# All up products of the MLP's first group placed inside the end of the attention phase, two of them in projection banks

## The chip, the cores and the metric

The kernel runs on one core of a Trainium2 chip. The metric is the device time of one execution in microseconds, taken as the median of three runs. The core has five engines that run their own instruction lists and meet at semaphores: TensorE (PE in the profile, with its weight loads as PEld), VectorE (DVE), ScalarE (ACT), GpSimd (POOL) and SyncE (SP), which issues DMAs.

## The reference

The kernel computes two layers over 64 graphs of 128 nodes and 256 features, `x` with an adjacency matrix for each graph. Layer 0 is a graph transformer, and the change stands where its attention ends and its MLP begins:

```python
nx = _ln(x, ln1_g, ln1_b)
q, k, v = heads(nx @ wq + bq), heads(nx @ wk + bk), heads(nx @ wv + bv)   # 8 heads of 32
attn = softmax(q @ k.T / sqrt(32) + bias(adj))
x1 = x + (attn @ v) @ wo + bo
n2 = _ln(x1, ln2_g, ln2_b)
x = x1 + gelu(n2 @ w1 + b1) @ w2 + b2          # w1 is 256 x 1024, w2 is 1024 x 256
```

Layer 1 (the hop phase) is a second attention with other weights, whose value product is repeated four times with a share of the start value added, then a residual and a norm. It is not touched.

## The kernel before

**Staging.** The 64 graphs are cut into 16 groups of 4 graphs. Three phases follow one another, each a block with one instruction list per engine: `attention_phase` for groups 0 to 15, `mlp_phase` for groups 0 to 15, `hop_phase`. Activations of all groups stay on the chip in `acts`. Float32 products are made of three products of split values (high with high, low with high, high with low), so an engine that makes an operand has to "split" it: a cast to the high part and a subtraction for the low part.

**Attention.** The order on each engine is written out by hand in a loop over periods `t`; in one period the group `t` is at its scores and the group `t - 1` at its value products. For each group PE makes, in order, eight transposes of probabilities (`transpose_probs`, units 0 to 7, line 479; unit `u` goes to PSUM bank `u % 4`), eight value products (`weigh`, line 492, bank 6) and two output products (`output`, line 518, bank 7, one for each pair of graphs). ACT makes the exponentials (line 684) and copies each transposed unit to SBUF (`copy_probs`, line 694). POOL multiplies probabilities by the inverse sums (line 393). DVE masks scores (line 786), inverts the sums (line 813), splits the result of the value products (`take_attention`, lines 842 and 845, once for each graph) and adds the output product to `acts` (`add_output`, line 854). Units 4 to 7 of a group need the exponentials of its slots 4 to 7, which ACT makes last.

**The MLP.** For each group, 512 rows: eight up products (`mlp_up`, line 182, six matmuls of 512 columns each; chunk `m` to bank `m % 4`), a GELU for each on ACT (line 1101, to one of four `hid` buffers), the split of each on DVE (`split_hidden`, lines 1121 and 1123), and eight down products on PE (line 1071, 12 matmuls of 256 columns each) that accumulate in banks 6 and 7. A down product waits for its split, a split for the down product that last used its buffer (`down_done`), a GELU for the split that last used its buffer. From group 1 on, up product `m` stands next to down product `m - 2`. In the middle of a group DVE makes the norm statistics of the next group and its normalised values; PE transposes them (`mlp_transpose`, line 174) into `tr`, the two projection banks 4 and 5; ACT copies and DVE subtracts (`mlp_split_high`, `split_low`), and the next group's up products can start. POOL adds the bias `b2` to a group (line 1041) once its values are normalised. In group 0 DVE also splits three weights of the hop phase (`refill_weight`), loaded by SP once the last `add_output` is done.

**Where the two phases meet.** The loop over periods runs one period past the last group. Its up products 0 and 1 of MLP group 0 stand between the transposes and the last value products of group 15, up products 2 and 3 behind all value products; 4 to 7 stand in the MLP phase, each ahead of a down product. GELUs and splits of group 0 stand in the MLP phase's block, behind all attention work of ACT and DVE.

Of the kernel before, what the change touches and what calls it, by code (L numbers as in the profile page):

```python
# [41 lines left out]
def graph_transformer(nc, x, adj, vec_cols, vec_rows, wq, wk, wv, wo, w1, w2, hwq, hwk, hwv, out):  # L42
# [23 lines left out]
    with outer:  # L66
# [67 lines left out]
        up_ready = sem("up_ready")  # L134
        down_done = sem("down_done")
# [7 lines left out]
        tr = bank[4:6]  # L143

# [33 lines left out]
        def mlp_up(g, m):  # L178

            todo = [(k, w, a) for k in range(KH) for w, a in products(w1_s, xnT)]  # L180
            for n, (k, w, a) in enumerate(todo):
                last = nc.tensor.matmul(bank[m % RING][:, :], w[:, k, m * 128:(m + 1) * 128],  # L182
                                        a[:, k, :], start=(n == 0), stop=(n == len(todo) - 1))
            last.then_inc(up_ready, 1)
# [65 lines left out]
        def attention_phase():  # L250
            s = ExitStack()
            with s:
# [182 lines left out]
                def _(pe):  # L435
# [32 lines left out]
                    def transpose_probs(g, unit):  # L468
# [99 lines left out]
                    for t in PERIODS:  # L568
# [16 lines left out]
                        if t == GROUPS + 1:  # L585
                            pe.wait_ge(pt_copied, GROUPS * SLOTS - 1)
                            mlp_up(0, 2)
                        if t == GROUPS + 1:
                            pe.wait_ge(pt_copied, GROUPS * SLOTS - 0)
                            mlp_up(0, 3)  # L590
# [19 lines left out]
                        if t == GROUPS + 0:  # L610
                            pe.wait_ge(mlp_split, KH + MC)
                            pe.wait_ge(m_lo_ready, 2)
                            pe.wait_ge(pt_copied, GROUPS * SLOTS - 3)
                            mlp_up(0, 0)
                        if t == GROUPS + 0:
                            pe.wait_ge(pt_copied, GROUPS * SLOTS - 2)
                            mlp_up(0, 1)
# [26 lines left out]
                        if 0 <= t < GROUPS:  # L644
                            transpose_probs(t, 2)

                @block.scalar
                def _(act):
# [53 lines left out]
                    for t in PERIODS:  # L702
# [34 lines left out]
                        if 0 <= t < GROUPS:  # L737
                            copy_probs(t, 4)
                        if 0 <= t < GROUPS:
# [3 lines left out]
                        if 0 <= t < GROUPS:  # L743
                            copy_probs(t, 6)
                        if 1 <= t + 2 < GROUPS:
                            project(t + 2, 1)
                        if t + 2 == GROUPS:
                            act.wait_ge(proj_ready, GROUPS * 8)
                            mlp_split_high(act, 0)

                @block.vector
                def _(dve):
# [162 lines left out]
                    for t in PERIODS:  # L915
# [83 lines left out]


        def mlp_phase():
            s = ExitStack()
            with s:
# [11 lines left out]
                gelu_done = sem("gelu_done")  # L1015
# [3 lines left out]
                def run(engine, group):  # L1019
                    group(0, prev=False, nxt=True)  # L1020
# [16 lines left out]
                def _(pool):  # L1037
# [7 lines left out]

                    run(pool, group)

                @block.tensor
                def _(pe):
                    hop_transpose = pe_project(pe, tr, group_x(0), xnT, None, h_proj_ready)[0]  # L1050

                    def up_chunk(g, m, early):
                        if m == 0:
                            pe.wait_ge(m_lo_ready, g * 2 + 2)
                        if not early:
                            pe.wait_ge(gelu_done, g * MC + m - RING + 1)
                        mlp_up(g, m)

                    def down_chunk(g, m, early):
# [17 lines left out]
                    def group(g, prev, nxt):  # L1077
                        for m in range(MC):
                            if prev or m >= RING:
                                up_chunk(g, m, early=not prev and m < RING)  # L1080
                            if m >= 2:
                                down_chunk(g, m - 2, early=not prev)
# [6 lines left out]
                        for m in (MC - 2, MC - 1):  # L1089
                            down_chunk(g, m, early=False)  # L1090

                    run(pe, group)

                @block.scalar
                def _(act):
                    def group(g, prev, nxt):
                        for m in range(MC):
                            act.wait_ge(up_ready, g * MC + m + 1)
                            if prev or m >= RING:
                                act.wait_ge(hid_split, g * MC + m - RING + 1)  # L1100
                            nc.scalar.activation(hid[m % RING][:, :], bank[m % RING][:, :], ACT.Gelu,  # L1101
                                                 bias=b1_folded[:, m:m + 1]).then_inc(gelu_done, 1)
# [8 lines left out]
                    act.wait_ge(resid_ready, GROUPS)  # L1111
                    run(act, group)

                @block.vector
                def _(dve):
                    def split_hidden(g, m, early):
# [9 lines left out]
                    def group(g, prev, nxt):  # L1126
                        for m in range(MC):
                            if prev and m == 0:
                                mlp_add_down(dve, g - 1)
                            split_hidden(g, m, early=not prev and m < RING)  # L1130
                            if not prev and m >= MC - 3:
                                refill_weight(m - (MC - 3))
# [20 lines left out]
                    dve.wait_ge(a_scores_ready, GROUPS * 2)  # L1153
                    run(dve, group)
# [917 lines left out]
```

## Time and profile before

| what | value |
|---|---|
| median of 3 runs | 1219.44 us (1218.2 to 1221.09) |
| the profiled execution | 1218.69 us, of which the trace's span is 1216.9 us |
| PE busy | 1184.4 us (97% of the span) |
| DVE, ACT, POOL busy | 1002.6, 817.3, 638.8 us |
| first down product of the MLP starts | 388.8 us after the span's start |
| last down product of the MLP starts | about 759 us |

A busy time is the sum over an engine's instructions. The profile's rows give, for an instruction or a merged run of equal ones, the start from the beginning of the span, the busy time, the engine, the source line, the operation with the tile it writes and those it reads, the count, and in square brackets how long the engine stood idle before it and which instruction of which engine ended that.

### The profile page before, as it was taken

The numbers are of one execution on the slowest core, as the hardware profiler recorded it, in microseconds if no ns is written. First come the engines' busy times: TensorE is split into PE (matmuls) and PEld (weight loads), VectorE is DVE, ScalarE is ACT, GpSimd is POOL, SyncE is SP. The second block draws the span as 40 slices with busy tenths as digits, with TensorE's granted clock in tenths as the row PEclk, the third lists the DMA queues.
The fourth block names the chain that finished last, engine by engine and source line by source line (L and its number), as shares of the span: only waits on it lengthen the run. The fifth ranks groups of instructions, "written<-read, shape, count | busy, mean of one in ns | idle before, by whom it ended". The sixth has DMA issues, their size and how long they took to land. (4 is left out here: it accounts for less than half of the span.)

```text
span 1216.9 us, 36975 instructions
## 1 busy us (share of the span) xinstructions
PE 1184.4 (97%) x13418; PEld 1029.2 (85%) x13418; DVE 1002.6 (82%) x3878; ACT 817.3 (67%) x2791; POOL 638.8 (52%) x553
## 2 busy tenths in 40 slices
PE   9999999999997999999999999899999999999986
PEld 8788888888876999999999999688888888888875
DVE  7899989898874867766776775589999999999997
ACT  3799898998994223222222222689899899888984
POOL 6778878778763211211121120366776666667673
PEclk9899999999999999999999999899999999999999
DMA  5110110100001000000000000000010011000001
GB/s 184 47 54 28 35 46 28 54 28 28 27 2 45 1 1 0 0 0 0 0 0 0 0 0 9 10 11 29 29 37 29 28 42 33 29 29 28 29 20 46
DMA packets 15324, 31.79 MB, mean 26 GB/s; under 512 B 1600, under 2 KB 4672, under 8 KB 15168
## 3 DMA queue, kind: packets, MB, share of 16 engines
q1 hardware_dynamic: 12480, 25.96, 6.4%
q10 hardware_dynamic: 2688, 3.81, 0.9%
q8 instruction: 90, 1.47, 0.5%
q14 instruction: 66, 0.54, 0.1%
HBM read 21.38 MB, written 8.39 MB: 24 GB/s over the span
## 5 line engine op out<-in xcount | busy, mean ns | idle before, releaser
L1101 ACT ACTIVATE hid<-bank,b_folded 128x512 f32<-128x512 f32 x128 | 88.3, 691 | 252.5 <-PE bank L182 252.5
L1302 POOL TENSOR_TENSOR h_probs<-h_probs,shares 128x512 f32<-128x512 f32 x128 | 132.8, 1043 | 168.3 <-DVE shares L1805 168.1
L684 ACT ACTIVATE probs<-probs,least 128x128 f32<-128x128 f32 x512 | 198.5, 397 | 13.8 <-DVE least L786 11.3
L1638 ACT ACTIVATE h_probs<-h_probs,h_least 128x128 f32<-128x128 f32 x512 | 198.4, 398 | 3.5 <-DVE h_least L1793 3.2
L393 POOL TENSOR_TENSOR probs<-probs,a_shares 128x512 f32<-128x512 f32 x128 | 131.6, 1042 | 74.2 <-DVE a_shares L813 71.9
L1071 PE MATMUL bank<-w_hi,hid_hi 128*128 128x256 f32 x512 | 146.4, 286 | 1.8 <-DVE hid_lo L1123 1.8
L1121 DVE CAST hid_hi<-hid 128x512 fp32r<-128x512 f32 x128 | 85.0, 664 | 73.7 <-ACT hid L1101 73.7
L1071 PE MATMUL bank<-w_hi,hid_lo 128*128 128x256 f32 x512 | 145.6, 284 | 0.0
L1071 PE MATMUL bank<-w_lo,hid_hi 128*128 128x256 f32 x512 | 145.4, 284 | 0.0
L156 POOL TENSOR_SCALAR var_eps<-moments 128x4 f32<-128x4 f32 x16 | 3.7, 229 | 240.9 <-DVE moments L151 240.9
L1793 DVE CUSTOM_DVE_ANT_0 h_probs<-bank,fill 128x128 f32<-128x128 f32 x512 | 117.5, 285 | 9.8 <-DVE bank L1779 3.5
L1429 PE MATMUL bank<-h_probsT,z 128*32 128x128 f32 x3968 | 122.4, 274 | 1.9 <-DVE z L1819 1.9
L786 DVE CUSTOM_DVE_ANT_0 probs<-bank,bias 128x128 f32<-128x128 f32 x512 | 116.3, 284 | 9.5 <-PE bank L243 4.8
L1429 PEld LDWEIGHTS bank<-h_probsT,z 128*32 128x32 f32 x3968 | 104.2, 110 | 12.1 <-issue 4.9
L1071 PEld LDWEIGHTS bank<-w_hi,hid_hi 128*128 128x128 f32 x512 | 98.5, 192 | 6.1 <-DVE hid_lo L1123 2.0
L1071 PEld LDWEIGHTS bank<-w_lo,hid_hi 128*128 128x128 f32 x512 | 98.5, 192 | 3.7
L1638 ACT ACTIVATION_READ_ACCUMULATOR h_probs<-h_probs,h_least 128x1 f32 x512 | 101.6, 198 | 0.0
L182 PE MATMUL bank<-xnT_hi,w_hi 128*128 128x512 f32 x256 | 101.1, 395 | 0.0
L182 PE MATMUL bank<-xnT_hi,w_lo 128*128 128x512 f32 x256 | 100.8, 394 | 0.0
L684 ACT ACTIVATION_READ_ACCUMULATOR probs<-probs,least 128x1 f32 x512 | 100.6, 196 | 0.0
L182 PE MATMUL bank<-xnT_lo,w_hi 128*128 128x512 f32 x256 | 99.6, 389 | 0.0
L1071 PEld LDWEIGHTS bank<-w_hi,hid_lo 128*128 128x128 f32 x512 | 98.5, 192 | 0.0
(154 smaller groups left out, 3527.2 us busy)
## 6 DMA issues: line engine op xcount, KB each, us to landing
xin<-x_in SPq DMA_DIRECT2D x16, 512.0 KB, 3.6
out<-y SPq DMA_DIRECT2D x31, 256.0 KB, 2.1
adj_sb<-adj_in SPq DMA_DIRECT2D x16, 256.0 KB, 3.9
h_adj_sb<-adj_in SPq DMA_DIRECT2D x16, 256.0 KB, 3.1
acts<-w ACTq DMA_DIRECT2D x2, 1024.0 KB, 11.1
rows<-vec_rows ACTq DMA_DIRECT2D x1, 640.0 KB, 6.4
acts<-wq ACTq DMA_DIRECT2D x1, 256.0 KB, 4.7
acts<-wk ACTq DMA_DIRECT2D x1, 256.0 KB, 5.0
```

Source lines behind the costliest of these rows:

```text
L156: nc.gpsimd.tensor_scalar(var_eps[:, :], moments[:, :, 1], EPS, None, ALU.add)\
L182: last = nc.tensor.matmul(bank[m % RING][:, :], w[:, k, m * 128:(m + 1) * 128], a[:, k, :], start=(n == 0), stop=(n == len(todo) - 1))
L393: nc.gpsimd.tensor_tensor(part, part, shares[slot % 2][:, :, :].unsqueeze(3) .broadcast_to([128, PAIR, KH, N]), ALU.mult).then_inc(normali ...
L684: last = nc.scalar.activation(probs[pair][:, j, h, :], probs[pair][:, j, h, :], ACT.Exp, scale=-1.0, bias=least[pair][:, j, h:h + 1], accu ...
L786: last = nc.vector.tensor_tensor_reduce(out=probs[pair][:, j, h, :], in0=score_bank[r][:, (2 * j + half) * N:(2 * j + half + 1) * N], in1= ...
L1071: last = nc.tensor.matmul(acc[j // 2][:, (j % 2) * F:(j % 2 + 1) * F], a[:, j * N:(j + 1) * N], w[:, m, :], start=(m == 0 and n == 0 and j ...
L1101: nc.scalar.activation(hid[m % RING][:, :], bank[m % RING][:, :], ACT.Gelu, bias=b1_folded[:, m:m + 1]).then_inc(gelu_done, 1)
L1121: nc.vector.tensor_copy(hid_hi[r][:, :], hid[r][:, :]).then_inc(hid_hi_ready, 1)
L1302: nc.gpsimd.tensor_tensor(part, part, shares[slot % 2][:, :, :].unsqueeze(3) .broadcast_to([128, PAIR, KH, N]), ALU.mult).then_inc(normali ...
L1429: product = nc.tensor.matmul(to[D * c:D * (c + 1), (2 * j + half) * N:(2 * j + half + 1) * N], z_[:, j, h * D:(h + 1) * D], probsT[pair][: ...
L1638: last = nc.scalar.activation(probs[pair][:, j, h, :], probs[pair][:, j, h, :], ACT.Exp, scale=-1.0, bias=least[pair][:, j * H + h:j * H + ...
L1793: last = nc.vector.tensor_tensor_reduce(out=probs[pair][:, j, h, :], in0=score_bank[r][:, q * N:(q + 1) * N], in1=fill[g % 2][:, PAIR * pa ...
```

## The change

All eight up products of MLP group 0 now stand in the attention's list of PE. The loop over periods ends one period earlier, and what its last period did for group 15 is written out by hand. Up products 0 and 1 go to `tr`, the projection banks 4 and 5, instead of banks 0 and 1, and stand ahead of the transposes of group 15; 2 and 3 stand ahead of transposes 4 to 7; 4 behind value products 4 and 5; 5 between the two output products; 6 and 7 behind the last one. In the MLP phase PE has only the eight down products of group 0. ACT makes the first four GELUs ahead of its last four copies of transposed probabilities, and enters the MLP phase's block ahead of them. DVE does so too: the last three `take_attention` and three `add_output` now stand in its MLP list, among the splits of the hidden values and the statistics and normalised values of group 1. Transposes 6 and 7 of group 15 gain a wait for GELUs 2 and 3, since up products 2 and 3 fill their banks.

```diff
-        def mlp_up(g, m):
+        def mlp_up(g, m, to=None):
+            to = bank[m % RING] if to is None else to
...
                         if (g, pair) == (GROUPS - 1, 1):
                             pe.wait_ge(pt_copied, g * SLOTS + unit - 3)
+                            if unit % 4 >= 2:
+                                pe.wait_ge(gelu_done, unit % 4 + 1)
...
-                    for t in PERIODS:
+                    for t in range(-1, GROUPS):
...
+                        if t + 1 == GROUPS:
+                            pe.wait_ge(mlp_split, KH + MC)
+                            pe.wait_ge(m_lo_ready, 2)
+                            mlp_up(0, 0, tr[0])
+                            mlp_up(0, 1, tr[1])
...
+                    last = GROUPS - 1
+                    weigh(last, 0)
+                    transpose_probs(last, 3)
+                    weigh(last, 1)
+                    output(last - 1, 1)
+                    weigh(last, 2)
+                    weigh(last, 3)
+                    for m in (2, 3):
+                        pe.wait_ge(pt_copied, last * SLOTS + m + 1)
+                        mlp_up(0, m)
+                    for unit in range(4, 8):
+                        transpose_probs(last, unit)
...
                     act.wait_ge(resid_ready, GROUPS)
+                    for m in range(RING):
+                        gelu(0, m, tr[m] if m < 2 else None, early=True)
+                    for unit in range(4, 8):
+                        copy_probs(GROUPS - 1, unit)
+                    for m in range(RING, MC):
+                        gelu(0, m)
...
+                    add_output(last - 1, 1)
+                    take_attention(last, 1)
+                    for m in range(3):
+                        split_hidden(0, m, early=True)
+                    take_attention(last, 2)
+                    mlp_norm_stats(dve, 1)
+                    take_attention(last, 3)
+                    add_output(last, 0)
+                    split_hidden(0, 3, early=True)
+                    dve.wait_ge(m_t_ready, 2)
+                    mlp_normalise(dve, 1)
+                    add_output(last, 1)
```

The order on ACT at the end of the attention, first before, then with the change (`probsT` is a copied unit, `hid` a GELU's result, the lines of the change are shifted):

```order
L694 ACTIVATE probsT0<-bank0 128x512
L694 ACTIVATE probsT1<-bank1 128x512
L694 ACTIVATE probsT2<-bank2 128x512
L694 ACTIVATE probsT3<-bank3 128x512
L1094 UNCONDITIONAL_BRANCH
L1101 ACT_TABLE_LOAD
L1101 ACTIVATE hid0<-bank0,b1_folded 128x512
L1101 ACTIVATE hid1<-bank1,b1_folded 128x512
L1101 ACTIVATE hid2<-bank2,b1_folded 128x512
L1101 ACTIVATE hid3<-bank3,b1_folded 128x512
```

The same place on ACT with the change, from the last exponentials on:

```order
L708 ACTIVATE probs1,sums1<-probs1,least1 128x128 x4
L1124 UNCONDITIONAL_BRANCH
L1132 ACT_TABLE_LOAD
L1132 ACTIVATE hid0<-bank4,b1_folded 128x512
L1132 ACTIVATE hid1<-bank5,b1_folded 128x512
L1132 ACTIVATE hid2<-bank2,b1_folded 128x512
L1132 ACTIVATE hid3<-bank3,b1_folded 128x512
L718 ACTIVATE probsT0<-bank0 128x512
L718 ACTIVATE probsT1<-bank1 128x512
L718 ACTIVATE probsT2<-bank2 128x512
L718 ACTIVATE probsT3<-bank3 128x512
L1132 ACTIVATE hid0<-bank0,b1_folded 128x512
```

The branch into the MLP block, the table load and four GELUs moved ahead of the four copies, and there is still one table load.

On DVE, before, from the last `take_attention` but two (`attT`) to the first split of a hidden value (`hid_hi`, `hid_lo`); `acts<-bank7` is `add_output`:

```order
L842 CAST attT0_hi<-bank6 128x256
L845 TENSOR_TENSOR attT0_lo<-bank6,attT0_hi 128x256
L854 TENSOR_TENSOR acts<-bank7,acts 128x512
L842 CAST attT1_hi<-bank6 128x256
L845 TENSOR_TENSOR attT1_lo<-bank6,attT1_hi 128x256
L854 TENSOR_TENSOR acts<-bank7,acts 128x512
L842 CAST attT1_hi<-bank6 128x256
L845 TENSOR_TENSOR attT1_lo<-bank6,attT1_hi 128x256
L854 TENSOR_TENSOR acts<-bank7,acts 128x512
L1114 UNCONDITIONAL_BRANCH
L1121 CAST hid_hi0<-hid0 128x512
L1123 TENSOR_TENSOR hid_lo0<-hid0,hid_hi0 128x512
```

On DVE with the change, from the branch on:

```order
L1156 UNCONDITIONAL_BRANCH
L880 TENSOR_TENSOR acts<-bank7,acts 128x512
L868 CAST attT0_hi<-bank6 128x256
L871 TENSOR_TENSOR attT0_lo<-bank6,attT0_hi 128x256
L1163 CAST hid_hi0<-hid0 128x512
L1165 TENSOR_TENSOR hid_lo0<-hid0,hid_hi0 128x512
L1163 CAST hid_hi1<-hid1 128x512
L1165 TENSOR_TENSOR hid_lo1<-hid1,hid_hi1 128x512
L1163 CAST hid_hi2<-hid2 128x512
L1165 TENSOR_TENSOR hid_lo2<-hid2,hid_hi2 128x512
L868 CAST attT1_hi<-bank6 128x256
L871 TENSOR_TENSOR attT1_lo<-bank6,attT1_hi 128x256
```

Three splits of hidden values now stand ahead of the `take_attention` of graph 2, on which the value products of graph 3 wait.

On PE with the change, around transposes 4 to 7 of group 15 (`bank<-ident,probs1`), between the up products into banks 3 and 0:

```order
L186 MATMUL bank3<-xnT_hi,w1_lo 128x512
L186 MATMUL bank3<-xnT_lo,w1_hi 128x512
L485 MATMUL bank0<-ident,probs1 128x128 x4
L485 MATMUL bank1<-ident,probs1 128x128 x4
L485 MATMUL bank2<-ident,probs1 128x128 x4
L485 MATMUL bank3<-ident,probs1 128x128 x4
L498 MATMUL bank6<-probsT0,v1 32x128 x4
L498 MATMUL bank6<-probsT1,v1 32x128 x4
L186 MATMUL bank0<-xnT_hi,w1_hi 128x512
```

Before, the three transposes 4 to 6 follow an output product directly, and the first up product follows transpose 7.

## Rows read from the trace of the kernel before

**Rows 1.** Windows, 409 to 755 us: length, busy time (instructions) by engine, clock, DMA.
```profile
409.00:755.00 346.00, 346.00 (x2244) 315.92 (x2243) 238.49 (x465) 98.15 (x148) 59.33 (x44) 1.00 0.00 1
```

**Rows 2.** Timeline of PE, from the last value products of group 14 to the first down product.
```profile
363.44 0.64 PE L492 MATMUL bank<-probsT,v 128*32 128x128 f32 x16
...
366.51 1.09 PE L479 MATMUL bank<-ident,probs 128*128 128x128 f32 x8 [2.43 <-POOL probs L393]
...
369.58 0.43 PE L492 MATMUL bank<-probsT,v 128*32 128x128 f32 x8
371.10 0.64 PE L492 MATMUL bank<-probsT,v 128*32 128x128 f32 x16 [1.10 <-DVE attT_lo L845]
...
374.81 1.53 PE L479 MATMUL bank<-ident,probs 128*128 128x128 f32 x12 [1.44 <-POOL probs L393]
...
377.04 0.48 PE L182 MATMUL bank<-xnT_hi,w_hi 128*128 128x512 f32 x1
...
379.97 0.42 PE L492 MATMUL bank<-probsT,v 128*32 128x128 f32 x8
380.32 0.39 PE L518 MATMUL bank<-wo_hi,attT_hi 128*128 128x256 f32 x1
...
381.95 0.65 PE L492 MATMUL bank<-probsT,v 128*32 128x128 f32 x16
...
388.81 0.39 PE L1071 MATMUL bank<-w_hi,hid_hi 128*128 128x256 f32 x1 [1.84 <-DVE hid_lo L1123]
```

**Rows 3.** Timeline of PE, group 0 of the MLP to the first up product of group 1.
```profile
393.28 0.39 PE L182 MATMUL bank<-xnT_hi,w_hi 128*128 128x512 f32 x1
...
397.47 0.28 PE L1071 MATMUL bank<-w_hi,hid_hi 128*128 128x256 f32 x1
...
398.90 0.40 PE L182 MATMUL bank<-xnT_hi,w_hi 128*128 128x512 f32 x1
...
404.54 1.04 PE L174 MATMUL bank<-ident,xn 128*128 128x128 f32 x8
...
408.29 0.49 PE L182 MATMUL bank<-xnT_hi,w_hi 128*128 128x512 f32 x1
```

**Rows 4.** Windows, 390 to 392 us, columns as in Rows 1.
```profile
390.00:392.00 2.00, 2.00 (x11) 2.00 (x11) 1.97 (x6) 0.00 (x0) 0.00 (x0) 0.50 0.95 309
```

**Rows 5.** Timeline of ACT, from the last exponential to the first two GELUs.
```profile
373.17 0.19 ACT L684 ACTIVATION_READ_ACCUMULATOR probs<-probs,least 128x1 f32 x1
...
378.76 1.28 ACT L1101 ACT_TABLE_LOAD   x1 [0.84 <-PE bank L182]
380.05 1.27 ACT L1101 ACTIVATE hid<-bank,b_folded 128x512 f32<-128x512 f32 x2
```

**Rows 6.** Timeline of DVE, from the last inversion of sums into group 0.
```profile
373.55 0.39 DVE L842 CAST attT_hi<-bank 128x256 fp32r<-128x256 f32 x1
...
374.32 0.68 DVE L854 TENSOR_TENSOR acts<-bank,acts 128x512 f32<-128x512 f32 x1
...
387.01 0.69 DVE L854 TENSOR_TENSOR acts<-bank,acts 128x512 f32<-128x512 f32 x1 [3.46 <-PE bank L518]
387.62 0.42 DVE L1121 CAST hid_hi<-hid 128x512 fp32r<-128x512 f32 x1
...
388.67 0.42 DVE L1121 CAST hid_hi<-hid 128x512 fp32r<-128x512 f32 x1
...
390.80 1.40 DVE L147 BATCH_NORM_STATS2 stats<-acts 128x6 f32<-128x256 f32 x4
...
398.39 2.52 DVE L1121 CAST hid_hi<-hid 128x512 fp32r<-128x512 f32 x1 [0.36 <-ACT hid L1101]
```

**Rows 7.** Timeline of POOL, the additions of `b2` to groups 0 and 1.
```profile
374.71 2.38 POOL L1041 TENSOR_TENSOR acts<-acts,rows 128x1024 f32<-128x1024 f32 x1
...
398.23 2.40 POOL L1041 TENSOR_TENSOR acts<-acts,rows 128x1024 f32 x1 [3.57 <-DVE xn L165]
```

**Rows 8.** DMA view, 380 to 400 us: the first hop weight, size, time to landing.
```profile
raw<-hwq SPq DMA_DIRECT2D x1, 256.0 KB, 4.7
```

More of the change, by code:

```diff
@@ L645, in _ @@
                             transpose_probs(t, 2)
+                    last = GROUPS - 1
[10 more added lines that the diff above has]
+                        transpose_probs(last, unit)
+                    weigh(last, 4)
+                    weigh(last, 5)
+                    pe.wait_ge(pt_copied, last * SLOTS + 5)
+                    mlp_up(0, 4)
+                    weigh(last, 6)
+                    weigh(last, 7)
+                    output(last, 0)
+                    pe.wait_ge(pt_copied, last * SLOTS + 6)
+                    mlp_up(0, 5)
+                    output(last, 1)
+                    for m in (6, 7):
+                        pe.wait_ge(pt_copied, last * SLOTS + m + 1)
+                        pe.wait_ge(gelu_done, m - RING + 1)
+                        mlp_up(0, m)
                 @block.scalar
@@ L700, in _ @@
                         project(0, chunk)
-                    for t in PERIODS:
+                    for t in range(-1, GROUPS):
                         if 0 <= t - 1 < GROUPS:
@@ L913, in _ @@
                     normalise(1)
-                    for t in PERIODS:
+                    for t in range(-1, GROUPS):
                         if t == 0:
@@ L1044, in group @@
                             mlp_root(pool, g + 1)
+                    group(0, prev=False, nxt=True)
                     run(pool, group)
@@ L1078, in group @@
                         for m in range(MC):
-                            if prev or m >= RING:
-                                up_chunk(g, m, early=not prev and m < RING)
+                            up_chunk(g, m)
                             if m >= 2:
-                                down_chunk(g, m - 2, early=not prev)
+                                down_chunk(g, m - 2)
                         if nxt:
@@ L1089, in group @@
                         for m in (MC - 2, MC - 1):
-                            down_chunk(g, m, early=False)
+                            down_chunk(g, m)
+                    for m in range(MC - 2):
+                        down_chunk(0, m, early=True)
+                    mlp_transpose(pe, 1)
+                    for m in (MC - 2, MC - 1):
+                        down_chunk(0, m, early=True)
                     run(pe, group)
@@ L1095, in _, with gelu @@
                 def _(act):
+                    copy_probs = att_end["copy_probs"]
+                    def gelu(g, m, of=None, early=False):
+                        act.wait_ge(up_ready, g * MC + m + 1)
+                        if not early:
+                            act.wait_ge(hid_split, g * MC + m - RING + 1)
+                        nc.scalar.activation(hid[m % RING][:, :], (bank[m % RING] if of is None else of)[:, :],
+                                             ACT.Gelu, bias=b1_folded[:, m:m + 1]).then_inc(gelu_done, 1)
                     def group(g, prev, nxt):
                         for m in range(MC):
[L1098 to L1102, printed above, removed]
+                            gelu(g, m)
                         if nxt:
@@ L1153, in _ @@
                     dve.wait_ge(a_scores_ready, GROUPS * 2)
+                    take_attention, add_output = att_end["take_attention"], att_end["add_output"]
+                    last = GROUPS - 1
+                    add_output(last - 1, 1)
[10 more added lines that the diff above has]
+                    add_output(last, 1)
+                    for m in range(RING, MC):
+                        split_hidden(0, m)
+                        if m >= MC - 3:
+                            refill_weight(m - (MC - 3))
+                    split_low(dve, 1, m_hi_ready, m_lo_ready)
                     run(dve, group)
```

44 lines of the change are left out of this document (15 added, 29 removed).

## The prediction

> **What bounds the kernel now.** I read the page first: PE is busy for 97% of the span, so time can come only from the places where PE stands idle or runs slowly, and the question is whether this change touches one. The windows say where it doesn't: from 409 to 755 us, nearly the whole MLP, PE is busy for all of its 346 us at full clock [rows 1]. What is won ahead of that stretch is therefore handed on undiminished, and no other engine can eat it there. Next I read PE's timeline where the phases meet. From the last value products of group 14 to the first down product there are four long waits: 2.43 and 1.44 us for POOL's normalised probabilities, 1.10 us for the split of an attention result, and 1.84 us for the first split of a hidden value [rows 2]. The first two end a chain through ACT's exponentials, DVE's sums and POOL, which PE can't shorten; it can only have other work to do. That work exists: up products depend on the MLP's input alone. The last loss stands just behind: after the 1.84 us wait the granted clock falls to 0.50, the level of 1.2 GHz [rows 4], and the first 24 matmuls of the down products, 388.81 to 393.28, take 4.47 us [rows 2, 3], where one down product at full clock takes 398.90 - 397.47 = 1.43 us, two 2.86 [rows 3]. That is 1.61 us. Waits and slow clock together are 8.4 us, the most that can be won.
>
> **The prices.** From starts of neighbouring rows of PE [rows 2, 3]: two up products (379.97 - 377.04) 2.93 us; an output product (381.95 - 380.32) 1.63; a value product (380.32 - 379.97) 0.35; twelve transposes 1.53, so 0.5 for a unit of four; a down product 1.43; the transposes of the next group with two down products (408.29 - 404.54) 3.75. On ACT, a table load 1.28, two GELUs 1.27, so 0.69 for one and 0.58 from one to the next [rows 5]; a copy of transposed probabilities has the same 128x512 shape and gets the same 0.58. On DVE, a split of an attention result (374.32 - 373.55) 0.77, an addition of an output product 0.6 to the next start (387.62 - 387.01), a split of a hidden value (388.67 - 387.62) 1.05, the statistics 1.40 [rows 6]. The counts of products, GELUs and splits don't change, and the added semaphore waits have no row of their own; each hand-over between engines I count at about 0.05.
>
> **The schedule with the change, step by step.** *Up products 0 and 1* follow the value products that end at 364.08: 364.08 + 2.93 = 367.0. The probabilities for the next transposes come at 366.5, so the first 2.43 us wait is filled and overrun by 0.5. What pays for the overrun: the two units take 1.0, to 368.0, and the third one waited for a mask until just then already (busy rows 366.51 + 1.09 = 367.6). The value product at 369.58 stands where it stood.
>
> *The output product of group 14* now follows it: 369.93 + 1.63 = 371.56, the wait of 1.10 is gone, two value products end at 372.26, *up products 2 and 3* at 375.19. The probabilities for transposes 4 to 7 come at 374.8, so the wait of 1.44 is filled too, overrun by 0.4.
>
> *ACT's new order makes a new wait.* Exponentials end at 373.36 [rows 5]. Table load to 374.64, GELUs end at 375.33, 375.91, 376.49 and 377.07. PE makes transposes 4 and 5 from 375.2 to 376.2 and then waits for GELU 2 until 376.55, for GELU 3 until 377.1. Behind the waiting transpose stand all of PE's value and output products. ACT's copies come behind the GELUs, 377.65 and 378.2, so value products 4 and 5 stand at 377.7 to 378.5; *up product 4* ends at 379.97. These small stops are 0.35, 0.1, 0.1 and 0.15 us.
>
> *DVE's new order makes a second one, and POOL makes it long.* DVE adds an output product from 373.55, splits graph 1 until 374.95, and is ready to cast the first hidden value at 375.4. At that time POOL adds `b2` to group 0, 374.71 to 377.09, which nothing in the change moves [rows 7]. The trace shows what such a meeting costs: a cast that stood under the same addition (398.23 to 400.63) took 2.52 us instead of 0.42 and ended 0.28 behind it [rows 6, 7]. So I let the cast end at 377.37, its split at 378.0, the three splits at 380.1, and graph 2's split at 380.9. Value product 6 waits for that one: from 379.97 to 380.95, 1.0 us. If the meeting cost nothing, the three splits would end at 378.6, graph 2's at 379.4, ahead of PE: the price lies between 0 and 1.0, and I take 1.0, since its nearest row is the same two instructions.
>
> *The rest.* Value products 6 and 7 to 381.65, output product to 383.3, up 5 to 384.75, output product to 386.4, up 6 and 7 to 389.3. DVE meanwhile needs statistics 1.40, a split 0.77, an addition 0.6, a split 1.05, the normalisation (no row; taken like the statistics) and an addition 0.6: 5.8 from 380.9, so it ends at about 387, held at 386.5 by the output product, still ahead of the 389.3 at which the first down product needs it. The wait of 1.84 is gone, and so I take the fall of the clock to be gone: the longest stop left is 1.0 us, where 2.43 before 366.51 cost no clock.
>
> *Group 0 in the MLP phase* is eight down products with no up product between: 389.3 + 6 x 1.43 = 397.9, plus 3.75 = 401.65, when up product 0 of group 1 starts. Before, it starts at 408.29 [rows 3]. What hid DVE's splits was two products for each, 2.8 us; now it is 1.43, and the last three splits each have a weight split of the same shape behind them, 2.1 in all. The cover holds because four splits are done ahead: counted on, the last split ends at about 397.4 and is needed at 400.2; the low halves of group 1 end at about 400.2 and are needed at 401.65. The first hop weight is requested when the last addition ends, 387.2, lands 4.7 later [rows 8], 391.9, and is used at 393.2.
>
> **The sum.** 408.29 - 401.65 = 6.6 us. The profiled execution took 1218.69 us around a span of 1216.9, so it would take 1212.1; the median of the runs shown is 0.75 higher, 1219.44, and becomes 1212.8 (-0.54%). Runs of before lie 1.4 us to either side, and about 0.2% (2.4 us) is what a measurement of this kernel can tell from no change.
>
> **A rule that speaks against it.** ACT and DVE now branch into the MLP block in the middle of the chain. DVE's old branch lay between 387.01 and 387.62 with instructions back to back; ACT's lay in a wait of 0.84 us that the trace puts down to PE [rows 5, 6]. So a branch on ACT costs 0 to 0.84, and I take 0, as on DVE. The Trainium skill ("Runtime: NRT & Kernel Launch", Instruction fetch mechanics) says that a taken branch out of the prefetched pages has to fetch its target before the engine goes on. It gives no price; by that rule ACT would stop for a whole fetch and the sum would shrink by it. These rows don't show such a stop, and the old waits could have covered one.
>
> **The rivals.** (a) *No meeting of cast and addition*: DVE or POOL comes a little earlier or later and the 1.0 us wait falls away. Gain 7.6, 1211.8. Against it: the cast is due 0.7 us after POOL has started and 1.7 before it ends. (b) *ACT stops at its moved branch until the MLP block's code is there.* GELU 2 and all behind it slip by the stop. Its bounds: 0.84, and the nearest whole transfer of the trace, 4.7 [rows 8], far larger than a page of code. Gain 5.8 down to 1.9, 1213.6 to 1217.5. (The Trainium skill's rule on branches, above, is this rival.) (c) *The clock still falls once*, since the stops between 376 and 381 come close together; one stretch as before costs 1.6: gain 5.0, 1214.4. Against it: the rows of that time are otherwise full of matmuls. (d) *Slower than before: the clock falls at the new stops and stays down through the down products.* At 1.2 GHz each us loses 1.61 / 4.47 = 0.36 us. From 376 to 401 that is 9.0, 2.4 more than is won: 1221.8. It decides at 6.6 / 0.36 = 18 us of slow clock. Against it: before, the slow stretch ended within 4.5 us of steady matmuls, and PE would be steady from 381 on. (e) *No effect*: the splits in group 0 become the bound after all, through slower weight splits or late loads. They would have to be late by 2.8 us to be felt at all and by about 7 to leave nothing under 0.2%: 1218 or so.
>
> **How the numbers follow.** Chances: the forecast, gain 5.6 to 7.2, 0.62; (a) 0.12; (b) 0.12; (c) 0.07; (e) 0.04; (d) 0.03. The likeliest time is 1212.8. The forecast with its 1.4 of runs spans 1210.8 to 1215.2, (a) reaches down to 1210.4, (c) lies inside, half of (b) too; with (d), (e) and the far half of (b), 0.13, left out, 1210.3 to 1215.8 holds a little over 8 in 10. Faster by over 0.2%: the forecast, (a), (c) and most of (b), 0.91; within it (e) and the far end of (b), 0.06; slower (d), 0.03.
>
> **What would show it.** Right: no PE wait above 1.1 us between 364 and the first down product; waits of transposes 6 and 7 for a GELU, together under 0.6; value product 6 waiting about 1 us for `attT_lo`; the first hidden cast lasting 2 us, ending just behind POOL's addition; clock 1.00 from 386 to 401; up product 0 of group 1 at 401 to 402; 346 us of full PE behind it as before. Wrong: ACT idle ahead of its table load (b), a down product waiting for `hid_lo` or a weight split (e), a clock of 0.5 after 376 (c, d).

## The result and the profile after

The changed kernel takes 1212.6 us (median of 6 runs, 1211.16 to 1212.76), the kernel before beside it 1219.29 us (6 runs, 1218.2 to 1223.95): ratio 0.9931, 95% interval 0.9917 to 0.9945. The prediction was 1212.8 us. The profiled execution took 1212.52 us around a span of 1210.7 us, where that of before took 1218.69 us around 1216.9.

One length measures the change alone: from the start of the last value products of group 14 to the start of up product 0 of MLP group 1. Call it the stage. Before, it is 408.29 - 363.44 = 44.85 us [rows 2, 3]. After, PE's timeline has these rows (start, length, line, operation, tiles, count, and in brackets the idle time before it with what ended it):

```profile
364.56 0.65 PE L498 MATMUL bank<-probsT,v 128*32 128x128 f32 x16
365.13 0.50 PE L186 MATMUL bank<-xnT_hi,w_hi 128*128 128x512 f32 x1
...
368.03 1.79 PE L485 MATMUL bank<-ident,probs 128*128 128x128 f32 x12
...
371.05 0.38 PE L524 MATMUL bank<-wo_hi,attT_hi 128*128 128x256 f32 x1
...
372.66 0.64 PE L498 MATMUL bank<-probsT,v 128*32 128x128 f32 x16
373.24 0.50 PE L186 MATMUL bank<-xnT_hi,w_hi 128*128 128x512 f32 x1
...
376.10 1.03 PE L485 MATMUL bank<-ident,probs 128*128 128x128 f32 x8
377.77 1.21 PE L485 MATMUL bank<-ident,probs 128*128 128x128 f32 x8 [0.64 <-ACT hid L1132]
378.91 0.75 PE L498 MATMUL bank<-probsT,v 128*32 128x128 f32 x16
379.59 0.50 PE L186 MATMUL bank<-xnT_hi,w_hi 128*128 128x512 f32 x1
...
382.27 0.65 PE L498 MATMUL bank<-probsT,v 128*32 128x128 f32 x16 [1.03 <-DVE attT_lo L871]
382.85 0.39 PE L524 MATMUL bank<-wo_hi,attT_hi 128*128 128x256 f32 x1
...
389.95 0.28 PE L1097 MATMUL bank<-w_hi,hid_hi 128*128 128x256 f32 x1
...
398.58 0.60 PE L177 MATMUL bank<-ident,xn 128*128 128x128 f32 x4
...
402.33 0.40 PE L186 MATMUL bank<-xnT_hi,w_hi 128*128 128x512 f32 x1
```

The four long waits of [rows 2] are gone. Up products 0 and 1 (365.13) stand where the 2.43 us wait was, the output product (371.05) follows the value products with no 1.10 in front, up products 2 and 3 (373.24) stand where the 1.44 was, and the first down product (389.95) starts without its 1.84. Two waits are new, 0.64 us for a GELU and 1.03 us for an attention split. The stage is 402.33 - 364.56 = 37.77 us, 7.08 shorter. That is nearly the difference of the lost times: before, waits of 2.43 + 0.44 (for a mask, at 368.05) + 1.10 + 1.44 + 1.84 and 1.61 of slow clock make 8.86; after, 1.67.

The same place on ACT and DVE, as in [rows 5, 6], and POOL's first addition of `b2`, as in [rows 7]:

```profile
374.29 0.19 ACT L708 ACTIVATION_READ_ACCUMULATOR probs<-probs,least 128x1 f32 x1
374.49 1.28 ACT L1132 ACT_TABLE_LOAD   x1
375.79 2.42 ACT L1132 ACTIVATE hid<-bank,b_folded 128x512 f32<-128x512 f32 x4
378.08 2.08 ACT L718 ACTIVATE probsT<-bank 128x512 f32<-128x512 f32 x4
```

```profile
375.76 0.42 DVE L871 TENSOR_TENSOR attT_lo<-bank,attT_hi 128x256 fp32r<-128x256 f32 x1
376.51 1.97 DVE L1163 CAST hid_hi<-hid 128x512 fp32r<-128x512 f32 x1 [0.32 <-ACT hid L1132]
378.52 0.69 DVE L1165 TENSOR_TENSOR hid_lo<-hid,hid_hi 128x512 fp32r<-128x512 f32 x1
...
381.70 0.42 DVE L871 TENSOR_TENSOR attT_lo<-bank,attT_hi 128x256 fp32r<-128x256 f32 x1
...
397.81 0.69 DVE L1165 TENSOR_TENSOR hid_lo<-hid,hid_hi 128x512 fp32r<-128x512 f32 x1
```

```profile
375.83 2.37 POOL L1067 TENSOR_TENSOR acts<-acts,rows 128x1024 f32<-128x1024 f32 x1
```

The first cast of a hidden value takes 1.97 us instead of 0.42, and it ends (378.48) 0.28 behind POOL's addition (378.20), as its model in [rows 6, 7] did. The rest of its split, two more splits and graph 2's split follow; that last one ends at 382.12 and releases the value products at 382.27.

The windows answer to [rows 1, 4] (length, busy time with instructions of PE, PEld, DVE, ACT and POOL, granted clock, DMA share, GB/s):

```profile
360.00:401.00 41.00, 39.23 (x359) 33.18 (x358) 31.11 (x101) 22.99 (x72) 14.47 (x12) 1.00 0.11 33
...
409.00:747.00 338.00, 338.00 (x2198) 308.95 (x2197) 233.65 (x456) 95.14 (x144) 59.34 (x44) 1.00 0.00 1
```

The granted clock is 1.00 throughout, and the long MLP stretch behind is as full as before. From up product 0 of group 1 to the end of the span there are 808.4 us, before 808.6: what the stage won was handed on. Yet the span is only 6.2 us shorter, since the stage began at 364.56 and not at 363.44. The work ahead of it hardly differs between the two kernels, and the difference is there early: a norm of DVE that starts at 65.90 us before starts at 67.18 with the change, 1.28 later. The last experiments turn to that difference.

### The profile page after: what moved, and what is told of

Same layout as the page of the kernel before. It is cut to its first block and busy times, and to the rows that moved or that the text cites. A ratio compares the mean times of both kernels' runs of the same rounds, so it can differ in the third digit from the quotient of the medians.

```text
span 1210.7 us, 36979 instructions
## 1 busy us (share of the span) xinstructions
PE 1181.6 (98%) x13418; PEld 1026.5 (85%) x13418; DVE 1001.9 (83%) x3878; ACT 815.8 (67%) x2791; POOL 638.0 (53%) x553
```

## The experiments

Theory: PE bounds the stage and fills its old waits with up products; what is left is the two new waits, of which the 1.03 comes from the meeting of the cast with POOL's addition; a wait that returns costs its length, and one of about 2 us can cost a fall of the clock besides. Rivals: the new waits have other causes, or something else bounds the stage. The times of e1 to e4 are of single runs beside a run of before at 1221.79 us; before took 1221.23 us beside e5 and e6, 1220.2 beside e7 to e10 and 1220.7 beside e11 and e12. All kernels below are edits of the changed kernel, but for those that say so.

**e1: POOL's addition of `b2` to group 0 goes ahead of its last normalisation.** In POOL's attention list, and out of its MLP list:

```diff
                             normalise_round(t - 1, 5)
+                        if t == GROUPS:
+                            pool.wait_ge(m_normed, 1)
+                            where = acts[:, 0:GF].rearrange("p (j f) -> p j f", j=G)
+                            nc.gpsimd.tensor_tensor(where, where, row("b2").unsqueeze(1).broadcast_to([128, G, F]),
+                                                    ALU.add).then_inc(b2_added, 1)
                         if 0 <= t - 1 < GROUPS:
                             normalise_round(t - 1, 6)
...
-                    group(0, prev=False, nxt=True)
+                    mlp_root(pool, 1)
```

> The changed kernel, with POOL's addition of b2 to group 0 moved ahead, between two of its normalisations of group 15, where POOL stood idle. The stage is counted from the last value products of group 14 to the first up product of MLP group 1: 44.85 us before, 37.77 with the change. My theory (the first hidden cast stands under that addition, and value product 6 waits for it): the cast takes 0.42 us instead of 1.97, the wait of 1.03 us for the attention split is gone, the stage is 36.6 to 36.9. Rival (three splits stand ahead of the attention split, and that alone makes the wait): the wait stays near 1 us and the stage near 37.8.

The time was 1210.63 us, the stage 401.30 - 364.61 = 36.69 us. The first cast on DVE and the addition on POOL:

```profile
376.56 0.43 DVE L1168 CAST hid_hi<-hid 128x512 fp32r<-128x512 f32 x1 [0.32 <-ACT hid L1137]
```

```profile
371.32 2.40 POOL L438 TENSOR_TENSOR acts<-acts,rows 128x1024 f32<-128x1024 f32 x1
```

The cast takes 0.43 us, the 1.03 us wait is gone, and the GELU wait (0.65) is the only one left. The stage is shorter by 1.08: the meeting causes the wait and costs all of it. (The Trainium skill, "SBUF — State Buffer", Who interferes with whom, has GpSimd share one pair of SBUF ports with a VectorE cast in a two-port mode, so that the later of the two blocks until the earlier is done. The traces agree with that blocking: 1.97 us in the changed kernel and 2.52 us before [rows 6] under the addition, 0.43 out of it; no run here shows in which mode the cast ran.)

**e2: DVE splits hidden values behind all its attention work.**

```diff
-                    take_attention(last, 1)
+                    for graph in (1, 2, 3):
+                        take_attention(last, graph)
+                    for pair in (0, 1):
+                        add_output(last, pair)
                     for m in range(3):
                         split_hidden(0, m, early=True)
-                    take_attention(last, 2)
                     mlp_norm_stats(dve, 1)
-                    take_attention(last, 3)
-                    add_output(last, 0)
...
-                    add_output(last, 1)
```

> The changed kernel, but on DVE the hidden splits follow behind all attention work again. My theory (the splits have to be done early because the down products of group 0 now follow one another): the 1.03 us wait at value product 6 goes, but down products 4 to 7 wait for splits, and the stage is 40 to 41.5 us. Rival (only the filling of PE's waits brings the gain, when the splits are made doesn't matter): the stage is 36.7 us.

The time was 1218.07 us, the stage 407.68 - 365.42 = 42.26 us. PE's timeline and the windows:

```profile
399.46 0.39 PE L1097 MATMUL bank<-w_hi,hid_hi 128*128 128x256 f32 x1 [3.77 <-DVE hid_lo L1165]
```

```profile
400.00:402.00 2.00, 2.00 (x11) 2.00 (x11) 1.93 (x5) 0.00 (x0) 0.00 (x0) 0.50 0.00 0
```

The attention wait is gone as in e1, but a down product late in group 0 waits 3.77 us for its split, and behind that stop the clock falls to 0.50. 4.5 us are lost against the changed kernel, a little more than expected. Nearly half of that is a second meeting with POOL. The late splits run into the addition of `b2` to group 1; first DVE's row, then POOL's:

```profile
396.70 2.71 DVE L1165 TENSOR_TENSOR hid_lo<-hid,hid_hi 128x512 fp32r<-128x512 f32 x1
```

```profile
396.52 2.34 POOL L1067 TENSOR_TENSOR acts<-acts,rows 128x1024 f32 x1 [1.69 <-DVE xn L168]
```

The subtraction takes 2.71 us instead of 0.69, ends at 399.41 and releases the down product at 399.46. In the changed kernel the same addition (387.88 to 390.29) falls where DVE stands idle, from 388.28 to 391.65. Without the meeting I estimate, from these rows, a stop of about 1.75 us and, if the clock still fell, a stage of about 40.2, inside the expected range and still 2.5 longer than the changed kernel's. So the early splits let eight down products run back to back, and they also keep DVE away from that addition.

**e3: up products 0 and 1 move directly ahead of 2 and 3.**

```diff
                             weigh(t - 1, 7)
-                        if t + 1 == GROUPS:
-                            pe.wait_ge(mlp_split, KH + MC)
-                            pe.wait_ge(m_lo_ready, 2)
-                            mlp_up(0, 0, tr[0])
-                            mlp_up(0, 1, tr[1])
...
                     weigh(last, 3)
+                    pe.wait_ge(mlp_split, KH + MC)
+                    pe.wait_ge(m_lo_ready, 2)
+                    mlp_up(0, 0, tr[0])
+                    mlp_up(0, 1, tr[1])
                     for m in (2, 3):
```

> The changed kernel, but up products 0 and 1 stand directly ahead of 2 and 3, so that PE's first wait for POOL, 2.4 us, is open again. My theory (the waits hang together: PE then reaches the places of the two new waits when GELUs and split are ready): the two new waits of 0.64 and 1.03 us go, and the stage is 38.2 to 38.8 us, only 0.4 to 1.0 longer. Rival (each filled wait counts by itself): 2.4 less the 0.5 overrun are lost, the stage is 39.5 to 40.

The time was 1217.06 us, the stage 406.79 - 367.58 = 39.21 us, between the two expectations. PE's timeline and the windows at the first stop:

```profile
370.65 2.69 PE L485 MATMUL bank<-ident,probs 128*128 128x128 f32 x12 [2.43 <-POOL probs L397]
```

```profile
371.00:374.00 3.00, 3.00 (x20) 2.20 (x20) 2.02 (x19) 2.69 (x9) 1.70 (x2) 0.50 0.01 3
```

The 2.43 us wait is back, and here the clock fell behind it: from these transposes to the next 16 value products 5.93 us pass, where the changed kernel needs 372.66 - 368.03 = 4.63. Without those 1.30 the stage would by this estimate be 37.91, 0.14 above the changed kernel's and 0.3 below what I expected, since both new waits vanished (ACT and DVE had more time, I take it). So, if the clock holds, filling the 2.43 us wait wins little by itself: it is overrun by 0.4, and the two new waits, 1.67, come with it. Where the clock falls behind that stop, the clock is the larger part.

**e4: up products 4 to 7 go back into the MLP phase**, each ahead of a down product, as before; 0 to 3 and the early GELUs and splits stay.

```diff
-                    pe.wait_ge(pt_copied, last * SLOTS + 5)
-                    mlp_up(0, 4)
...
-                    for m in range(MC - 2):
-                        down_chunk(0, m, early=True)
+                    for m in range(2, MC):
+                        if m >= RING:
+                            up_chunk(0, m)
+                        down_chunk(0, m - 2, early=True)
```

> The changed kernel, but up products 4 to 7 stand in the MLP phase again, each ahead of a down product. My theory (4 to 7 fill waits for DVE's attention splits and additions): PE waits about 2.7, 1.0 and 1.5 us between value product 5 and the first down product, and the stage is 41 to 43.5 us, the larger value if the clock falls. Rival (they are the same work wherever they stand): the stage stays at 37.8 to 38.2 us.

The time was 1215.76 us, the stage 405.49 - 363.64 = 41.85 us, and PE waits at three places besides the 0.64 us for a GELU:

```profile
381.36 0.65 PE L498 MATMUL bank<-probsT,v 128*32 128x128 f32 x16 [2.62 <-DVE attT_lo L863]
...
384.56 0.36 PE L524 MATMUL bank<-wo_hi,attT_hi 128*128 128x256 f32 x1 [0.94 <-DVE acts L872]
...
387.52 0.35 PE L1089 MATMUL bank<-w_hi,hid_hi 128*128 128x256 f32 x1 [1.29 <-DVE acts L872]
```

4.08 us of the gain of 7.08 are lost: up products 4 to 7 are what PE has to do while DVE splits and adds. The clock stays at 1.00 through all of them. So with these four left behind, more than half of the change is gone.

**e5 and e10: the kernel before, with 18 or 8 products of the identity in the gap ahead of the first down product** (the diff is that of e5; they write a transpose buffer that is free then). They ask whether the clock at 389 us fell because PE had stood still.

```diff
+                    for _ in range(18):
+                        nc.tensor.matmul(tr[0][:, 0:N], ident[:, :], ident[:, :], start=True, stop=True)
                     run(pe, group)
```

> The kernel before, with 18 matmuls of 128 columns on a constant into a bank that is free, put into the 1.84 us wait ahead of the first down product; their result is not used. My theory (the clock falls because PE stood still there): the clock stays at 1.00 from 388 to 394, the first 24 matmuls of the down products take 2.86 us instead of 4.47, and the stage from the last value products of group 14 to the first up product of group 1 is 43.2 us instead of 44.85. Rival (the burst of weight and adjacency loads that starts there takes the clock down): nothing changes, 44.8 us.

> The kernel before with 8 filler products (128 columns, on the identity, into a transpose buffer) ahead of group 0's first down product, in place of 18. At 0.22 us each they take 1.75 us and fit in the wait of 1.84 us that stood there. Theory (the clock fell at 389 us of the kernel before because TensorE had stood still, and the loads of weights had no part in it): the granted clock stays at 1.00 between 388 and 396 us while the loads burst as before, and that place loses about 1.6 us: stage 43.2 us, more if the clock falls after the 2.43 us wait instead. Rival (the clock fell from what else started there): it falls at 388 to 394 again and the stage stays at 44.85 us.

e5 took 1221.24 us, stage 46.11; e10 took 1222.58 us, stage 410.78 - 365.33 = 45.45. In e10 the filler ran from 390.78 to 392.78. Its windows, at the filler and 20 us earlier:

```profile
370.00:379.00 9.00, 7.90 (x57) 6.05 (x58) 3.47 (x16) 4.99 (x20) 5.33 (x5) 0.50 0.01 2
389.00:398.00 9.00, 8.94 (x69) 8.41 (x68) 6.48 (x17) 1.35 (x2) 1.02 (x2) 1.00 0.46 147
```

In both the clock stays at 1.00 through the filler and the down products, though the hop weights land there as before. From the start of the filler to the transposes of group 1, e10 needs 407.03 - 390.78 = 16.25 us; before, from the start of the wait at 388.81 - 1.84 = 386.97, 404.54 - 386.97 = 17.57 [rows 2, 3], 1.32 more. By themselves the two runs leave a rival: in both the clock had fallen 20 us earlier, behind the 2.42 us wait at 368 us, and that may have spared them the second fall. The changed kernel's own window at the loads settles that the loads are not the cause:

```profile
389.00:398.00 9.00, 9.00 (x73) 8.80 (x73) 5.86 (x12) 1.17 (x2) 1.29 (x1) 1.00 0.47 147
```

There the same loads land, PE has worked without a stop since 382.27, the clock has not fallen since 360 us, and it stays at 1.00. So the fall at 389 goes with PE's standing still, not with the loads. But neither filled stage became shorter, since now the clock fell at 369 us, in e10 for more than 9 us. My 18 products were also too many by more than half: each took 0.22 to 0.25 us (the profile counts two matmuls for each), so they filled 3.9 us where 1.84 were free.

**e11 and e12: the kernel before, unchanged.** Does the fall at 369 us come and go by itself?

> The kernel before, unchanged, profiled once more. Theory (TensorE's clock after the stops at 366 to 369 and at 389 us is drawn anew in each execution): the four waits of 2.4, 1.1, 1.4 and 1.8 us stand as before, and the granted clock falls at 389 to 393 or at 367 to 380 us, or at both: stage 44.8 to 46.5 us. Rival (a fall at 389 and none at 369 belong to this program, and the fall at 369 in the filled kernels came from the filler): clock below 1 at 389 to 393 only, stage 44.8 to 44.9 us.

> The same kernel a third time, with the same two expectations: by the theory the stretches of slow clock between 360 and 400 us differ among the three profiles, by the rival they agree.

They took 1217.98 and 1221.22 us, with spans of 1216.2 and 1219.4. The rival's numbers came true: stages of 44.87 and 44.86 us (44.85 in the first profile), the clock below 1 only behind the 1.84 us wait. The kernel before never lost its clock at 369 in three executions; e3, e5 and e10 did, each behind the same wait of 2.4 us. The filler stands 20 us behind that place and e3 has none, so it can't be the cause. What decides it stays open.

**e6: both new waits removed.** To e1's edit, up products 2 and 3 go first, to the projection banks, and 0 and 1 to ring banks 2 and 3, which the first two transposes don't need; ACT makes two GELUs, its four copies, then two GELUs; DVE spreads the splits.

ACT's part of the edit:

```diff
-                    for m in range(RING):
-                        gelu(0, m, tr[m] if m < 2 else None, early=True)
+                    for m in (0, 1):
+                        gelu(0, m, bank[m + 2], early=True)
                     for unit in range(4, 8):
                         copy_probs(GROUPS - 1, unit)
+                    for m in (2, 3):
+                        gelu(0, m, tr[m - 2], early=True)
```

> The changed kernel without its two new waits: POOL's b2 addition moved ahead as in the first experiment; up products 2 and 3 go to the projection banks and 0 and 1 to banks 2 and 3, ACT makes GELUs 0 and 1 first, then the four copies, then GELUs 2 and 3, and DVE puts attention splits between the hidden splits. My theory: no PE wait above 0.3 us is left in the stage, which is 35.9 to 36.5 us instead of 37.77, and the time is 1210.5 to 1211.3 us, 0.6 to 0.7% under the kernel before. Rival (other waits of ACT, DVE or POOL take the place of these two): the stage is 37 us or more and the time that of the change, 1212.6.

The stage was 404.23 - 368.22 = 36.01 us without one wait of PE, as expected, but the median 1213.37 us (6 runs; ratio 0.9932, 0.9918 to 0.9947) was 2 us above my number: the stage had started at 368.22. The next three runs ask whether that start belongs to the program.

**e7, e8 and e9: the changed kernel, e1's and e6's once more**, beside one another.

> The changed kernel once more, unchanged, beside the two variants of this call. Both theories: stage from output(14)'s last value products to up product 0 of group 1 lasts 37.7 to 37.9 us as in its first profile. Theory (the time ahead of the stage is drawn anew in each execution, it is no property of a program): the stage starts anywhere from 363.4 to 368.2 us after the span's start, not again at 364.56. Rival (the start belongs to the program): 364.4 to 364.7 again, and a median of 1212.4 to 1212.9.

> The b2 addition of group 0 ahead of the last normalisation, timed in rounds. Theory (late splits cost 1.0 to 1.1 us of the stage and nothing later takes it back): stage 36.6 to 36.8, median 1.0 to 1.2 us below the changed kernel's beside it, if their starts agree. Rival (the gain is taken back later in the span): the stage is as short, but the median is within 0.4 us of the changed kernel's.

> Both waits gone, timed in rounds once more. Theory (the late start at 368.22 us was that of one execution): stage 35.9 to 36.1, its start between 363.4 and 368.2 like the others, median 1.6 to 1.9 us below the changed kernel's. Rival (the late start belongs to this program): stage 35.9 to 36.1 again but started at 367.5 to 368.5, a long issue wait of about 3.7 us at VectorE's first probabilities again, and a median of 1213.0 to 1213.7.

| | stage | its start | median (range, runs) | ratio (95%) |
|---|---|---|---|---|
| e7, changed kernel | 37.77 | 364.41 | 1212.13 (1209.92 to 1213.23, 4) | 0.9924 (0.9896 to 0.9953) |
| e8, `b2` early | 36.70 | 364.70 | 1213.43 (1209.58 to 1213.77, 5) | 0.9928 (0.9902 to 0.9954) |
| e9, both waits gone | 36.01 | 363.00 | 1213.52 (1209.28 to 1213.86, 5) | 0.9937 (0.9916 to 0.9958) |

The stages repeat to 0.01 us, the starts don't: e6 and e9 are one program and began theirs at 368.22 and 363.00. e12 and e11, another, differ by 366.07 - 362.87 = 3.20, and their spans by the same 3.2. Where the start-up loses it, by DVE's timeline and the windows, first e6 and then e9:

```profile
24.82 0.29 DVE L817 CUSTOM_DVE_ANT_0 probs<-bank,bias 128x128 f32<-128x128 f32 x1 [3.74 <-issue]
```

```profile
12.00:20.00 8.00, 8.00 (x31) 6.85 (x31) 6.19 (x24) 0.92 (x3) 6.68 (x6) 0.57 0.62 219
```

```profile
21.74 0.29 DVE L817 CUSTOM_DVE_ANT_0 probs<-bank,bias 128x128 f32<-128x128 f32 x1 [0.53 <-issue]
```

```profile
12.00:20.00 8.00, 8.00 (x45) 6.94 (x45) 6.21 (x23) 2.75 (x5) 6.69 (x6) 1.00 0.62 211
```

In e6 the clock is low between 12 and 20 us (mean 0.57) and DVE stands 3.74 us ahead of its first probabilities, with no releaser named ("issue"); in e9 the clock is 1.00 and DVE stands 0.53. The stand is no loss of its own, for DVE masks the scores that PE makes, and waits for a semaphore that PE's score products raise. Their rows, again e6 and then e9:

```profile
23.43 1.17 PE L247 MATMUL bank<-kT,qT 32*128 32x128 f32 x32
```

```profile
20.36 1.17 PE L247 MATMUL bank<-kT,qT 32*128 32x128 f32 x32
```

DVE starts 1.39 and 1.38 us behind them, and in each of the eleven traces, of fourteen, that show such a stand (0.5 to 3.7 us long) it is 1.38 or 1.39. The slow clock delays PE, and DVE waits for it. That is 3.1 of the 5.2 us between e6 and e9; in the rest of the start-up the clock is lower in e6 too (0.57 against 0.79 from 32 to 40 us, 0.83 against 1.00 from 50 to 60). So a late start is no fixed property of a program, though e7 with its 364.41 (364.56 in the first profile) and e8 with its 364.70 (e1: 364.61) alone would have spoken for the rival. Whether one program draws it more often is not settled: 9 of the 11 timed runs of "both" lie at 1213.15 to 1213.86 us, 1 of 10 of the changed kernel's above 1213, and 3 of 6 of those with `b2` early. e8 and e9 therefore show the 1.07 and 1.76 us in the stage, and their profiled spans (1209.0 and 1207.5, e7's 1210.5) are shorter, but no median shows it: I expected them 1.0 to 1.9 us below the changed kernel's beside them, and they lie 1.3 and 1.4 above it. Neither is a proven improvement on the changed kernel.

## Why the prediction was right

- **The waits that go.** All four are gone as their steps say. Up products 0 and 1 took 2.90 us (2.93 predicted), the pair 2 and 3 2.86; taken back by the later start of 1.12 us, the output product stands at 369.93, as computed (369.58 + 0.35).
- **ACT's new wait.** One of 0.64 us at the third transpose; the small stops were summed to 0.7, but the sign was given as "together under 0.6", which it just misses. No second one shows.
- **DVE's new wait.** 1.03 us at value product 6, 1.0 predicted; e1 shows the named cause.
- **The clock.** 1.00 from 360 to 401 us. The fall at 389 went with PE's stop (e5, e10 and the changed kernel's window at the loads), so filling that stop was worth the 1.6. The argument for it was weaker than the result: that a 2.4 us stop costs no clock was read off one profile and is not safe, since three other programs lost it there, and the prediction's own rows had a stop of 1.84 us that lost it where 2.43 us had kept it. e4's stop of 2.62 us kept it too, so the length of a stop does not decide by itself. The stops that were left, 0.64 and 1.03 us, cost no clock in any of the four profiles that have one or both and no longer stop (the first, e1, e7, e8).
- **Group 0.** Six down products take 398.58 - 389.95 = 8.63 us (8.6 predicted) without a wait. The last split ends at 398.50, less 1.12 is 397.38 (397.4 predicted).
- **The mis-sized term.** From the first of the two output products to the first down product I counted 389.3 - 381.65 = 7.65 us, with 1.63 for an output product. Measured are 389.95 - 382.85 = 7.10 for the same two output and three up products, 1.42 on average; the two output products took 1.53 and 1.43. In the row behind the 1.63 the output product stood between value products, and at both of these changes the next matmul starts 0.21 to 0.23 us behind the one before it, where inside the product it is 0.12. With 0.1 lost elsewhere, this is the difference between the predicted 6.6 and the 7.08 of the stage.
- **The end.** 7.08 in the stage, -1.12 from the start-up and 0.2 behind make the 6.2 of the two spans. The medians differ by 6.7, which the start-up's scatter blurs; that 1212.6 lies so close to 1212.8 is partly luck.
- **The rivals.** (a) didn't happen, e1 is what it would have been. (b) gave nothing: ACT's table load starts 0.01 us behind the last read of its sums. The Trainium skill's rule ("Runtime: NRT & Kernel Launch", Instruction fetch mechanics), that a taken branch out of the prefetched pages waits for its target, cost nothing here; no run shows whether the target had been fetched. (c) and (d) didn't happen here, but e2 shows the first at its stop of 3.77 us. (e) didn't happen; e2 shows it too, as soon as the splits are late, with 2.0 us of its stop from POOL's second addition, which the prediction did not place.

## What to carry to other kernels

Fill a wait of the bounding engine with work that hangs on nothing, but move the consumers' work forward with it: of the 7.08 us, 4.5 were gone when DVE's splits stayed late, and 4.08 when four up products that PE could make while DVE split stayed behind. Then look at what the moved work now meets on other engines: one addition on GpSimd, unmoved, cost 1.08, and with the splits late the next one took 2.0. An idle stretch with no releaser named is not yet a mystery: look for the semaphore in the code and the row that raises it. Measure a change of some us in one stage by the length of that stage in the trace; the whole time of one program scattered by more than these variants differ.

## What I had not expected of the hardware

The stage repeats within 0.02 us from execution to execution, while the time ahead of it differs by up to 5.2 us between two executions of one program, e6 and e9, most of it before 71 us (a norm that starts at 70.64 and 65.86), along with stretches of low clock. I did not find why the clock is low there in one execution and not in the other. And the clock can fall at a stop at which it held in other programs: behind the same 2.4 us wait it kept 1.00 in three profiles of the kernel before and fell to 0.50 in e3, e5 and e10, for more than 9 us in e10.
